# Two-layer graph attention: a timetable in quarter slots per engine, probabilities times V in four batches per graph

### What is the reference?

```python
# layer 0: additive attention
h  = einsum('bni,oi->bno', x, W_fc)
f1, f2 = h @ a1, h @ a2
s  = where(adj == 0, -1e9, leaky_relu(f1[:, :, None] + f2[:, None, :], 0.2))
x  = layernorm(x + elu(softmax(s, axis=2) @ x))
# layer 1: eight heads of 32 features, masked, with a gate
q, k, v = x @ Wq.T, x @ Wk.T, x @ Wv.T
s  = where(adj != 0, q @ k.T / sqrt(32), -inf)        # per head, 512 x 512
c  = softmax(s, axis=-1) @ v
g  = sigmoid(concat([c, x], axis=2) @ Wg.T + bg)
x  = layernorm(x + g * x + (1 - g) * c)
```

### Which lines change?

Each engine's program is now made from tables. A graph has 128 ticks, four to a unit; `AT_X[n]` is the tick, counted from the start of the graph's own attention, at which the n-th piece of X is put into that engine's program, and negative numbers are ahead of it. Each engine walks the ticks by itself and keeps its semaphore waits, so a table sets only the order within an engine. `AT_PACK` has one number per head, in the order of the heads. `attend_v` is called four times at one tick, in four places per graph. VectorE copies 12 of the 32 turned units where it copied 6. The projections to Q and K and the x part of the gate are made in halves of three matmuls. The waits of a copy on `c_mm` stand only at the first copy of a quarter on each engine, and the empty instructions (`hold`) are gone.

```diff
-    PE_V = (11, 12, 13, 15, 20, 21, 21, 22, 27, 28, 30, 31, 36, 37, 37, 38)
-    BY_VECTOR = (0, 4, 6, 9, 13, 23)
+PER = 128
+AT_SCORES = tuple(4 * u for u in range(32))
+AT_TURN = tuple(4 * u + 8 for u in range(32))
+AT_LOAD_X = (-878,)
+AT_LOAD_ADJ = (-917,)
+AT_PACK = (-732, -739, -671, -726, -685, -698, -712, -716)
+AT_STORE = (-307,)
+AT_ATTEND_V = (45, 45, 45, 45, 76, 76, 76, 76, 125, 125, 125, 125, 140, 140, 140, 140)
+AT_PROJECT_QK = (-23, -22, -18, -17, -13, -9, -8, -6)
+AT_STAGE_LO = (-18, -14, -6, -3)
+AT_APPLY = (264, 269)
+AT_NODE = (-235, -216, -214, -206)
+BY_VECTOR = (0, 1, 2, 5, 6, 7, 11, 12, 13, 18, 20, 21)
...
+def due(table, tick, graphs):
+    for n, first in enumerate(table):
+        g, rest = divmod(tick - first, PER)
+        if rest == 0 and 0 <= g < graphs:
+            yield g, n
...
-            def pack_head(half, j):
-                h = half * HPH + j
+            def pack_head(g, h):
+                half, j = h // HPH, h % HPH
+                wait(sp, qk_lo, 4 * g + 2 * half + 2)
+                wait(sp, s_mm, U * (g - 1) + (2 * half + 1) * Q + 2 * j + 2)
                 rows = slice(j * DK, j * DK + DK)
                 for part in range(PARTS):
...
-                if attend:
-                    for j in range(HPH):
-                        if j == 0:
-                            sp.wait_ge(qk_lo, 4 * b + 4)
-                            hold(sp)
-                        wait(sp, s_mm, U * (b - 1) + 3 * Q + 2 * j + 2)
-                        pack_head(1, j)
-                if pre:
-                    for j in range(HPH):
-                        if j == 0:
-                            sp.wait_ge(qk_lo, 4 * (b + 1) + 2)
-                            hold(sp)
-                        wait(sp, s_mm, U * b + Q + 2 * j + 2)
-                        pack_head(0, j)
+            for tick in TICKS:
+                for g, n in due(AT_LOAD_X, tick, B):
+                    load_x(g)
+                for g, n in due(AT_LOAD_ADJ, tick, B):
+                    load_adj(g)
+                if tick == WEIGHTS_IN:
+                    load_weights()
+                for g, h in due(AT_PACK, tick, B):
+                    pack_head(g, h)
+                for g, n in due(AT_STORE, tick, B):
+                    store(g)
...
-                    for n in range(4 * NT):
-                        if u == PE_V[n] and attend:
-                            attend_v(b, n // NT, n % NT)
+                for g, n in due(AT_ATTEND_V, tick, B):
+                    attend_v(g, n // NT, n % NT)
```

More of the change, by code:

```diff
@@ L37 @@
 BIG = 3e38
+PER = 128
+AT_SCORES = tuple(4 * u for u in range(32))
+AT_MASKED = tuple(4 * u for u in range(32))
+AT_EXP = tuple(4 * u for u in range(32))
+AT_TURN = tuple(4 * u + 8 for u in range(32))
+AT_COPY = tuple(4 * u + 12 for u in range(32))
+AT_LOAD_X = (-878,)
[3 more added lines that the diff above has]
+AT_ATTEND_V = (45, 45, 45, 45, 76, 76, 76, 76, 125, 125, 125, 125, 140, 140, 140, 140)
+AT_TURN_F2 = (-154,)
+AT_TURN_RECIP = (84, 152)
+AT_PROJECT_V = (4, 5, 17, 18)
+AT_TURN_Z = (-110, -108, -98, -91)
+AT_AGGREGATE = (-108, -103, -100, -92, -80, -76, -72, -66)
+AT_GATE_X = (168, 195, 210, 218)
+AT_GATE_C = (199, 199, 227, 228)
+AT_TURN_X1 = (-38, -30)
+AT_PROJECT_QK = (-23, -22, -18, -17, -13, -9, -8, -6)
+AT_TURN_Y = (256, 260)
+AT_NORMALISE = (118, 166)
+AT_MASK_Z = (-146, -142, -129, -126)
+AT_LEAKY = (-138, -113, -108, -99)
+AT_COPY_V = (14, 24)
+AT_GATED = (235,)
+AT_NODE = (-235, -216, -214, -206)
+AT_RECIP = (68, 140)
+AT_RESIDUAL = (-82, -57)
+AT_ELU = (-74, -55)
+AT_BIAS = (-117,)
+AT_Z_RECIP = (-92,)
+AT_STATS_1 = (-61, -49)
+AT_SPLIT_X1 = (-30, -27)
+AT_STAGE_LO = (-18, -14, -6, -3)
+AT_STATS_2 = (261, 263)
+AT_APPLY = (264, 269)
+AT_COPY_RECIP = (90, 157)
+AT_COPY_Z = (-113, -109, -94, -77)
+AT_EXP_Z = (-117, -114, -106, -99)
+AT_SCALE_H = (-91, -89, -68, -67)
+AT_EXP_H = (-85, -61)
+AT_TANH = (209, 231)
+AT_COPY_X1 = (-38, -33)
+AT_STAGE_HI = (-24, -17, -12, -6)
+AT_NORM_2 = (173,)
+AT_GATE_SUM = (167,)
+AT_ADD_F1 = (-218, -216, -192, -168)
+AT_GATE_PARTS = (89,)
+AT_NORM_1 = (-163, -135)
+AT_MASK_FRONT = (-259,)
+AT_MASK_BACK = (-132,)
+AT_X1_FRONT = (-150,)
+AT_X1_BACK = (-42,)
+AT_WEIGHTS = (-98, -97, -96, -95)
+WEIGHTS_IN = -877
+FIRST, LAST = -917, 269
+BY_VECTOR = (0, 1, 2, 5, 6, 7, 11, 12, 13, 18, 20, 21)
+BANK_F2 = 0
+BANK_Z = (1, 0, 2, 0)
+BANK_AGG = (1, 1)
+BANK_V = (1, 2)
+BANK_ROWS = (0, 0)
+BANK_GATE = (2, 1)
+BANK_X1 = (2, 0)
+BANK_QK = (2, 1, 2, 1)
+BANK_Y = (2, 0)
+def due(table, tick, graphs):
[3 more added lines that the diff above has]
+            yield g, n
 def two_layer_gat(nc, x, adj, w_fc, w_attn, wq_t, wk_t, wv_t, wg_t, bg, eye, out):
@@ L110, in scalar_copies, with first_copy @@
         return u + 1 - vector_copies(u)
+    def first_copy(u):
+        return not any(by_vector(n) == by_vector(u) for n in range(u // Q * Q, u))
     def wait(eng, sem, value):
-        if not (isinstance(value, int) and value <= 0):
+        if value > 0:
             eng.wait_ge(sem, value)
-    def hold(eng):
-        eng.nop(nofuse=True)
     with ExitStack() as ctx:
@@ L253, in two_layer_gat @@
         block = ctx.enter_context(nc.Block())
[L255 to L261, removed]
         @block.sync
@@ L337, in _, with split_mm @@
             mm = nc.tensor.matmul
+            turn = nc.tensor.transpose
             pe.wait_ge(consts_in, 64)
             for a in range(2):
-                last = mm(misc[0][:, a * H:a * H + H], attn_in[:, a:a + 1].to_broadcast([OF, P]), fc_in,
+                last = mm(misc[BANK_F2][:, a * H:a * H + H], attn_in[:, a:a + 1].to_broadcast([OF, P]), fc_in,
                           start=True, stop=True)
             last.then_inc(wf_mm, 1)
-            def scores(b, u):
+            def split_mm(dst, pairs, start=True, stop=True):
+                for n, (a, c) in enumerate(pairs):
+                    last = mm(dst, a, c, start=start and n == 0, stop=stop and n == len(pairs) - 1)
+                return last
@@ L387, in attend_v, with turn_f2 @@
                     last.then_inc(c_mm, 1)
-            def recip_rows(b, half, bank):
-                pe.wait_ge(rec_wide, 2 * b + half + 1)
+            def turn_f2(g):
+                pe.wait_ge(f_done, 2 * NT * (g + 1))
+                if g == 0:
+                    pe.wait_ge(wf_done, 1)
+                wait(pe, x1_copied, 2 * (g - 1) + 2)
+                for t in range(NT):
+                    last = turn(misc[BANK_F2][:, t * P:t * P + P], f12[:, g % 2, 1, t:t + 1].to_broadcast([P, P]),
+                                ident[:])
+                last.then_inc(f2_rows, 1)
@@ new lines, in turn_recip @@
+            def turn_recip(g, half):
+                pe.wait_ge(rec_wide, 2 * g + half + 1)
+                if half == 0:
+                    if g + 1 < B:
+                        wait(pe, z_copied, 4 * (g + 1) + 4)
+                    else:
+                        if g >= 1:
+                            wait(pe, rec_copied, 2 * (g - 1) + 2)
+                        else:
+                            wait(pe, x1_copied, 2 * g + 2)
+                if half == 1:
+                    if g + 2 < B:
+                        wait(pe, z_copied, 4 * (g + 2) + 2)
+                    else:
+                        if g >= 1:
+                            wait(pe, applied, 4 * (g - 1) + 4)
+                        else:
+                            if g + 1 < B:
+                                wait(pe, x1_copied, 2 * (g + 1) + 2)
+                            else:
+                                wait(pe, rec_copied, 2 * g + 1)
@@ L392, in recip_rows @@
                 for qt in range(NT):
-                    last = nc.tensor.transpose(bank[:, qt * P:qt * P + P], s_wide[:, qt].rearrange("p j d -> p (j d)"),
-                                               ident[:])
+                    last = turn(misc[BANK_ROWS[half]][:, qt * P:qt * P + P],
+                                s_wide[:, qt].rearrange("p j d -> p (j d)"), ident[:])
                 last.then_inc(rec_rows, 1)
[L397 to L401, removed]
@@ L546, in _, with project_v @@
-            run(pe, step)
+            def project_v(g, t):
+                if t == 0:
+                    pe.wait_ge(x1_lo_done, KT * (g + 1))
+                    if g == 0:
+                        pe.wait_ge(w_lo_done, 4)
+                if t == 0:
+                    wait(pe, qk_lo, 4 * g + 4)
+                if t == 2:
+                    if g >= 2:
+                        wait(pe, applied, 4 * (g - 2) + 2)
+                    else:
+                        wait(pe, qk_lo, 4 * g + 3)
+                rows = slice(t * P, t * P + P)
+                pairs = [(a[:, g % 2, kt, rows], w[:, 2, kt]) for kt in range(KT)
+                         for a, w in ((x1_hi, w_hi), (x1_hi, w_lo), (x1_lo, w_hi))]
+                last = split_mm(misc[BANK_V[t // 2]][:, t % 2 * H:t % 2 * H + H], pairs)
+                if t % 2 == 1:
```

(324 more changed lines are left out.)

664 lines of the change are left out of this document (163 added, 501 removed).

### Where does the old version spend its time?

The page is one execution under the profiler, slowest core; times in us unless marked ns, Lnnn a source line. Parts: engine busy times, 40 slices in busy tenths (PEclk is TensorE's granted clock), DMA queues, the critical chain, the costliest instruction groups (busy, mean ns, idle before and its releaser), DMA issues.

```text
span 1107.6 us, 22351 instructions
## 1 busy us (share of the span) xinstructions
PE 1004.1 (91%) x6916; PEld 694.3 (63%) x6916; DVE 823.1 (74%) x2316; ACT 819.9 (74%) x1953; POOL 273.5 (25%) x307
## 2 busy tenths in 40 slices
PE   4589999999999999999999999999998999999994
PEld 3465666667666666666666666666666666676562
DVE  6487878678686867878687787868778786776761
ACT  2277778778787777878777787878778787787772
POOL 1212223131322223132132223313122231311103
PEclk9799999999999999999999999999999999999997
DMA  4261707135080623508053260804417071330601
GB/s 165 50 160 25 186 1 193 37 78 152 16 215 1 178 53 72 158 2 228 2 133 98 53 176 1 215 15 121 109 36 194 1 195 35 77 96 16 157 1 38
DMA packets 64068, 103.53 MB, mean 93 GB/s; under 512 B 9264, under 2 KB 27088, under 8 KB 63952
## 3 DMA queue, kind: packets, MB, share of 16 engines
q1 hardware_dynamic: 63952, 102.11, 35.6%
HBM read 26.58 MB, written 8.39 MB: 32 GB/s over the span
## 4 chain that ended last, share of the span: by engine, by line
PE 58%; ACT 12%; DVE 12%; issue 9%; POOL 1%; ACTq 0%; DVEq 0%; POOLq 0%
PE misc L400 17%; PE ps_t L367 14%; PE ps_c L384 9%; PE misc L472 9%; PE ps_s L351 6%; ACT probs L768 4%; DVE ps_s L627 3%; ACT probs_t L747 3%; ACT z L787 2%; DVE z L636 2%; PE misc L457 1%; ACT recip_b L753 1%; PE misc L541 1%; ACT x_t L821 1%; DVE z L657 1%
## 5 line engine op out<-in xcount | busy, mean ns | idle before, releaser
L627 DVE CUSTOM_DVE_ANT_0 ps_s<-ps_s,mask_add 128x512 f32<-128x512 f32 x512 | 355.8, 697 | 212.6 <-PE ps_s L351 209.0
L768 ACT ACTIVATE probs<-ps_s,s_min 128x512 f32<-128x512 f32 x512 | 354.2, 692 | 203.1 <-DVE s_min L627 133.4
L367 PE MATMUL ps_t<-ident,probs 128*128 128x128 f32 x2048 | 326.3, 282 | 16.3 <-ACT probs_t L747 16.3
L367 PEld LDWEIGHTS ps_t<-ident,probs 128*128 128x128 f32 x2048 | 229.1, 141 | 158.0 <-issue 88.6
L351 PE MATMUL ps_s<-qk_pack 128*128 128x512 f32 x512 | 252.8, 494 | 23.7 <-ACT probs L768 18.3
L747 ACT COPY probs_t<-ps_t 128x512 f32<-128x512 f32 x416 | 245.0, 589 | 0.3 <-PE ps_t L367 0.3
L384 PE MATMUL ps_c<-probs_t,v 128*32 128x256 f32 x2048 | 156.7, 389 | 2.1 <-ACT probs_t L747 0.8
L351 PEld LDWEIGHTS ps_s<-qk_pack 128*128 128x128 f32 x512 | 97.1, 190 | 60.7 <-issue 29.8
L472 PE MATMUL misc<-x_in,z_t 128*128 128x256 f32 x512 | 131.2, 381 | 0.0
L768 ACT ACTIVATION_READ_ACCUMULATOR probs<-ps_s,s_min 128x1 f32 x512 | 101.5, 198 | 0.0
L384 PEld LDWEIGHTS ps_c<-probs_t,v 128*32 128x32 f32 x2048 | 44.2, 108 | 78.3 <-issue 69.5
(11 more groups left out here) (76 smaller groups left out, 1443.9 us busy)
## 6 DMA issues: line engine op xcount, KB each, us to landing
qk_pack<-stage SPq DMA_DIRECT2D x512, 128.0 KB, 2.4
adj_in<-adj SPq DMA_DIRECT2D x16, 1024.0 KB, 6.8
x_in<-x SPq DMA_DIRECT2D x16, 512.0 KB, 4.3
out<-y_out SPq DMA_DIRECT2D x16, 512.0 KB, 5.0
probs_t<-wq_t SPq DMA_DIRECT2D x1, 256.0 KB, 6.9
probs_t<-wk_t SPq DMA_DIRECT2D x1, 256.0 KB, 7.1
probs_t<-wv_t SPq DMA_DIRECT2D x1, 256.0 KB, 6.9
probs_t<-wg_t SPq DMA_DIRECT2D x1, 256.0 KB, 7.2
```

Source lines behind the costliest of these rows:

```text
L367: last = nc.tensor.transpose(ps_t[u % 2][:, kt * P:kt * P + P], probs[:, u % 2, kt * P:kt * P + P], ident[:])
L627: vec.tensor_tensor_reduce(ps_s[u % 2][:], ps_s[u % 2][:], mask_add[:, par, qt], -SCALE, BIG, ALU.add, ALU.min, s_min[:, u:u + 1]).then_in ...
L768: fun(probs[:, u % 2], ps_s[u % 2][:], ACT.Exp, bias=s_min[:, u:u + 1], scale=-1.0, accum_out=s_sum[:, h, qt:qt + 1]).then_inc(s_exp, 1)
```

### How fast was the old version?

| | |
|---|---|
| time, median of 3 | 1110.91 us (1110.48 to 1111.61) |
| profiled execution, its own time | 1109.43 us |
| span of the profile | 1107.6 us |
| granted TensorE clock, mean | 0.987 |
| PE busy | 1004.1 us, 91% |
| DVE busy | 823.1 us, 74% |
| ACT busy | 819.9 us, 74% |
| POOL busy | 273.5 us, 25% |
| scores, first and last start | 51.7 and 1077.4 us |

### Did it help?

Slower: a run takes 10.4% more time than it did.

The changed kernel takes 1226.35 us, median of 4 runs (1224.15 to 1229.7), beside 1110.91 us: 1.104 times as long, 95% interval 1.101 to 1.107. That is slower by 115.4 us, or 7.2 us for each of the 16 graphs.

What follows compares the result with a forecast made beforehand. PE was taken to bound the kernel before (91% busy, 64.1 us per graph). Per graph + 11 waiting, - 2 batches and idle time, + 0 to 2 late x and clock: about + 9.5, times 16 + 152, hence 1260 us (1190 to 1315).

Steps and rivals of the forecast that it cites:

- Head 2 is the last of 32 issues and lands 25.5 us after the first can start: SyncE's queue: head 2, needed by unit 4, is packed last and lands after 32 x 0.73 + 0.4 + 1.7 us.
- TensorE reaches unit 4 after 13 to 15 us and then stands about 11 us per graph: TensorE before unit 4: two batches lie in that stretch, then it waits for head 2, + 11 us per graph.
- The clock may drop in the pause, 0 to 2 us with late x: TensorE's pause before unit 4: late x and a clock that may drop add 0 to 2 us per graph.
- x and the store mostly hide in the same wait: Loads of x and adj behind head 2, ScalarE's last scaling behind the store: both mostly hidden in unit 4's wait.
- Minus 2 us a graph for the batches and some idle time made good: TensorE: batches of probabilities times V and some idle time made good take 2 us off each graph.
- 1.3 to 2.8 was forecast: TensorE's work: saving in us per graph from four batches and ten changes of shape fewer, an estimate.
- For probabilities times V the forecast: TensorE: 12 single tiles and two pairs take 8.9 us per graph before; four batches take 7.6.
- 9.5 us a graph: Whole graph: + 11 of waiting, - 2 for batches and idle time, + 0 to 2 for late x and clock.
- 11.5 us for the waits and the clock: The loss per graph: + 11 us of waiting before unit 4, + 0 to 2 for late x and clock.

### Why was the prediction right, and which size was off?

**The main cause, outright.** SyncE issues every DMA of this kernel in one order, and one issue of a pack takes it 0.65 to 0.74 us. The change put three things behind a long run of packs: head 2, which unit 4 needs; the store, which ScalarE's last scaling needs; and x, which VectorE's node terms need, themselves moved from unit 12 to unit 5. TensorE stood 191 us for packs in the changed kernel, and its clock fell with the pauses, to 0.91 in the mean where it was 0.987. With the three put ahead and all else as changed, the kernel took 986.9 us instead of 1226.4. With the changed order of heads put into the old kernel, that took 1320.3 us instead of 1110.4.

**The sum, measured.** Order, changed kernel less the one with the three put ahead: + 239.4 us. All other parts of the change, that kernel less the one before: - 124.0 us. Together + 115.4 us, as measured. The split is that of these two steps: put into the old kernel, the order of the heads costs 210 us. Per graph, the 239 us are 191.1 / 16 = 11.9 us of waiting for packs and (974.8 - 926.9) / 16 = 3.0 us of longer busy time of TensorE, most of it the lower clock: the same work from unit 4's scores to unit 5's took 4.56 us behind the pause (577.04 to 581.60) and 2.55 us without one (517.11 to 519.66).

**Head 2 is the last of 32 issues and lands 25.5 us after the first can start: held.** It was 25.1 us. The issues were somewhat quicker than the 0.73 us read from the trace before (21.50 us for 32 in the first graph).

**TensorE reaches unit 4 after 13 to 15 us and then stands about 11 us per graph: held.** It was ready 14.2 us after the first pack and stood 10.86 us, and 1.85 us more for head 0, which now comes second in the queue; the prediction did not name that one.

**The clock may drop in the pause, 0 to 2 us with late x: the mechanism held, the size was a little more, 3.0 us.** The granted clock was 0.65 just behind the pause.

**x and the store mostly hide in the same wait: held, and more follows from it than the prediction said.** The store lay behind six heads and not three, and ScalarE's wait for it still ended 4.9 us ahead of unit 4. In the changed kernel VectorE waited 7 us for x in all. But moving one or two of the three leaves the loop held by another. Head 2 alone put early gave 16 us, the store alone 9 us; head order and store together gave 48 us, and then VectorE waited 197 us for x. Only with x ahead too did the rest, 191 us, come at once. Whoever judges by removing one wait at a time sees little and blames the rest of the change, as my own expectation of about 1050 us for head order and store together shows: it missed by 128 us.

**Minus 2 us a graph for the batches and some idle time made good: this step failed, by size.** The rest of the change is worth 124.0 / 16 = 7.75 us a graph, in two parts.

TensorE's work is the larger one. Its busy time fell from 1004.1 to 926.9 us with the three put ahead, 77.2 us or 4.8 us a graph, where 1.3 to 2.8 was forecast. For probabilities times V the forecast was close. Their own busy time fell from 156.7 to 123.8 us, 2.1 us a graph. Two of the four batches taken apart again, 80 groups of tiles more in the run, made TensorE 17.7 us busier; by that the 160 groups that the change saves are worth about 35 us, 2.2 us a graph, an estimate. The other 42 us or so the prediction did not have. Some of it shows at the turns, whose busy time fell from 326.3 to 309.8 us; which part of the change brings it stays open. The Trainium skill, page "TensorEngine Tiling (Array Packing)", section "Key Properties", says that a change of tiling mode drains TensorE; this fits the 0.44 us of a further tile in a row beside 0.57 us for one alone, though no run here shows the drain itself.

The other part is idle time: TensorE was idle for 103.5 us of the span before and for 61.5 us with the three put ahead, 2.6 us a graph less. (The two profiled executions differ by 119 us, the medians by 124.) These are the small waits of the old timetable. Scores and turns on ScalarE, and the turns of z on VectorE and ScalarE, waited 18.3 + 16.3 + 16.3 + 5.7 = 56.6 us in the kernel before; with the order mended 13.6 us of that kind are left. Two batches taken apart again cost 36 us, not the 11 to 24 expected from TensorE's work, as 16 us of them are such waits. What the twelve copies by VectorE, the dropped empty instructions, the halved projections and the new slots bring each was not measured apart.

**Luck in the number.** The prediction's 9.5 us a graph had 11.5 us for the waits and the clock, where 15.0 were measured, 55 us too little over 16 graphs. It had 2 us for the saving, where 7.75 were measured, 92 us too little. The two errors partly cancel. With the saving alone put right the sum would have given about 1171 us, below the range that was stated.

### What carries over to other kernels?

Where one engine issues all DMAs in order, price the queue like a compute engine: count issues times the length of one, and look at the place of whatever the next unit needs. Every transfer behind a long run has its own customer; if several are late together, find them all from the order of the program, since the trace shows only the last, and mend them together before the rest of a change is judged. The Trainium skill, page "DMA: Bandwidth & Descriptors", section "Anatomy of one DMA — SWDGE (gpsimd) path", says that semaphore waits are made by the issuing sequencer before dispatch, not by the DMA engines; the traces agree. In the kernel with the three put ahead SyncE's queue stood 219.5 us, in 14 waits, for VectorE's residual sum before loads of x; and in the changed kernel store and x went out only after the packs ahead of them (568.65 and 575.40 us, with the first pack at 551.98).

### What did the runs show of the hardware that was not expected?

A 128 KB copy from on-chip memory to on-chip memory took the queue 0.65 to 0.74 us per issue over a long run of them: 11.69 us for 16 in the kernel before, 20.80 us for 32 in the old kernel with the changed order of heads, 22.64 us for 32 in the fastest one. This hardly changed with the load on the DMA engines. The kernel before issued its second 16 packs beside the loads of x and adj in 11.79 us, while the time from issue to landing rose from 2.4 to 4.2 us.

VectorE's node terms are 0.42 us each when alone and were 1.64 and 1.25 us at 591.73 and 593.31 us in the changed kernel, where GpSimd's subtraction of 2.40 us had started at 590.70:

```profile
591.73 1.64 DVE L679 CUSTOM_DVE_ANT_0 unused<-x_in,wf 128x256 bf16<-128x256 f32 x1
...
593.31 1.25 DVE L679 CUSTOM_DVE_ANT_0 unused<-x_in,wf 128x256 bf16<-128x256 f32 x1
```

```profile
590.70 2.40 POOL L950 TENSOR_TENSOR diff<-x_t,c_t 128x1024 f32<-128x1024 f32 x1 [24.34 <-DVE c_t L640]
593.18 1.10 POOL L952 TENSOR_SCALAR summ<-c_t 128x1024 f32<-128x1024 f32 x1
```

In that trace 26 of the 128 node terms ran beside these two GpSimd instructions, and took 1.24 to 1.64 us. The other 102 took 0.40 to 0.43 us, 7 of them beside GpSimd's `mask_add`. In the kernel before none ran beside these two, and all took 0.42 to 0.43 us. The mean rose from 421 to 625 ns. That the two engines hold each other up is the likely reason, and no run isolated it.
